# GpSimd's waits at other gathers, and layer 2 of three chunks in one accumulator of 512 columns

**Trace summary.** How to read it: one execution, slowest core, us unless ns; L and a number is a source line. 1 busy time by engine, 2 the same in 40 slices (tenths; PEclk the granted TensorE clock), 3 DMA queues, 4 the chain that set the end, 5 groups by cost and what they waited for, 6 DMA issues and landing times.

```text
span 226.7 us, 3717 instructions
## 1 busy us (share of the span) xinstructions
PE 182.1 (80%) x1568; PEld 137.9 (61%) x1568; DVE 74.8 (33%) x145; ACT 67.6 (30%) x110; POOL 99.8 (44%) x112
## 2 busy tenths in 40 slices
PE   3998397629860899869499998694989979999996
PEld 2344145318440687559486875484868659878894
DVE  4022458832610373413122334222124343421320
ACT  0685237612520161402114224021142232221112
POOL 4777174742774064737463647374716410000000
PEclk9999769985996599988769999996799999999999
DMA  5999529420572011413211114142211221000000
GB/s 156 290 386 388 211 48 335 153 59 3 106 279 46 3 32 36 98 38 73 57 35 35 35 28 105 38 83 45 46 25 38 52 57 35 16 0 3 0 0 0
DMA packets 10124, 19.68 MB, mean 87 GB/s; under 512 B 5638, under 2 KB 5770, under 8 KB 10108
## 3 DMA queue, kind: packets, MB, share of 16 engines
q1 hardware_dynamic: 6636, 12.62, 17.4%
q0 software_dynamic: 3328, 6.82, 13.1%
q10 hardware_dynamic: 144, 0.01, 0.0%
HBM read 18.00 MB, written 1.44 MB: 86 GB/s over the span
## 4 chain that ended last, share of the span: by engine, by line
PE 45%; issue 19%; another core or an unknown queue 11%; POOL 7%; DMA 7%; ACT 5%; DVE 4%; SPq 1%; POOLq 1%; DVEq 0%; ACTq 0%
PE acc L723 9%; PE acc L727 8%; PE acc L724 8%; POOL rows L373 7%; PE feat L705 5%; DMA rows<-in_emb,index 4%; PE turned L801 4%; PE turned L824 2%; ACT w1h L392 2%; PE feat L687 2%; DMA pairs<-pair_scratch 2%; PE turned L870 2%; PE turned L815 1%; DVE w0l L554 1%
## 5 line engine op out<-in xcount | busy, mean ns | idle before, releaser
L373 POOL DMA_INDIRECT rows<-in_emb,index x104 | 98.7, 949 | 81.7 <-issue 26.8
L723 PE MATMUL acc<-w1h,y_split 128*128 128x512 f32 x64 | 28.1, 440 | 0.3 <-ACT y_split L410 0.3
L727 PE MATMUL acc<-w1h,y_split 128*128 128x512 f32 x64 | 25.8, 404 | 0.0
L724 PE MATMUL acc<-w1l,y_split 128*128 128x512 f32 x64 | 25.7, 401 | 0.0
L397 ACT COPY featT<-feat 128x512 f32<-128x512 f32 x16 | 17.3, 1083 | 27.4 <-PE feat L687 14.3
L610 DVE SCALAR_TENSOR_TENSOR y_split<-turned,y_split 128x512 fp32r<-128x512 f32 x16 | 11.1, 692 | 31.9 <-ACT y_split L410 29.1
L687 PE MATMUL feat<-ident,rows 128*128 128x128 f32 x104 | 16.6, 277 | 5.0 <-DMA rows<-in_emb,index 4.7
L410 ACT ACTIVATE y_split<-turned 128x512 fp32r<-128x512 f32 x16 | 9.6, 602 | 34.6 <-PE turned L801 34.6
L723 PE MATMUL acc<-w2h,y_split 128*128 128x256 f32 x64 | 19.9, 311 | 0.0
L687 PEld LDWEIGHTS feat<-ident,rows 128*128 128x128 f32 x104 | 12.4, 141 | 11.2 <-DMA rows<-in_emb,index 7.1
L705 PE MATMUL feat<-featT 128*59 128x54 f32 x256 | 11.6, 250 | 8.9 <-ACT featT L397 4.5
(11 more groups left out here) (92 smaller groups left out, 273.9 us busy)
## 6 DMA issues: line engine op xcount, KB each, us to landing
w1r<-in_w SPq DMA_DIRECT2D x8, 512.0 KB
w2r<-in_w SPq DMA_DIRECT2D x4, 512.0 KB, 3.6
rows<-in_emb,index POOLq DMA_INDIRECT x104
w0r<-in_w_pairs SPq DMA_DIRECT2D x3, 512.0 KB
pair_scratch<-dots SPq DMA_DIRECT2D x8, 104.0 KB
top<-in_top_rows SPq DMA_DIRECT2D x1, 768.0 KB
pair_scratch<-dots SPq DMA_DIRECT2D x8, 71.5 KB
v<-in_bw SPq DMA_DIRECT2D x1, 512.0 KB
```

Source lines behind the costliest of these rows:

```text
L373: pool.indirect_dma_start(rows[:, i, :], None, table, bass.IndirectOffsetOnAxis(ap=index[:, c, i:i + 1], axis=0)).then_inc(s_gather[LOTS * ...
L723: nc.tensor.matmul(dst, ah, wh, start=first, stop=False)
L724: nc.tensor.matmul(dst, ah, wl, start=False, stop=False)
L727: return nc.tensor.matmul(dst, al, wh, start=False, stop=end)
```

**Starting point.**

| what | value |
| --- | --- |
| median of 3 runs | 226.43 us (225.78 to 227.06) |
| the profiled execution's own time | 228.53 us |
| span of its trace | 226.7 us |
| TensorE matmul busy | 182.1 us (80%) |
| TensorE weight load busy | 137.9 us (61%) |
| VectorE, ScalarE, GpSimd busy | 74.8, 67.6, 99.8 us |
| chain that ended last: TensorE / issue / another core or an unknown queue | 45% / 19% / 11% |
| mean granted TensorE clock | 0.909 |

**Reference program.**

```python
bot_out = _mlp(dense_x, [bw0, bw1, bw2], [bb0, bb1, bb2])            # 13 -> 512 -> 256 -> 128
gathered = jnp.stack([emb[t][sparse_x[:, t]] for t in range(26)], axis=1)
features = jnp.concatenate([bot_out[:, None, :], gathered], axis=1)  # 512 x 27 x 128
Z = jnp.einsum('bnd,bmd->bnm', features, features)
interact = Z[:, LI, LJ]                                              # 351 pairs
x = jnp.concatenate([bot_out, interact], axis=1)                     # 479 values
y = _mlp(x, [tw0, tw1, tw2, tw3, tw4], [tb0, tb1, tb2, tb3, tb4])    # 479 -> 1024 -> 1024 -> 512 -> 256 -> 1
# _mlp: x = relu(x @ W + b) for each layer
```

**Patch.** The waits inside GpSimd's sequence of gathers move. Before, GpSimd waits ahead of gathers 16, 21, 31, 44, 49, 57, 64, 70, 75, 83, 90, 96 and 101; after, ahead of 14, 21, 28, 33, 38, 44, 50, 56, 63, 70, 76, 82, 89, 96 and 102. The wait for the bottom network's second layer is gone; three new ones wait for the first turned lot (14), for all eight turned lots of chunk 0 (28), and for the first half of layer 0 of chunk 0 (38).

Layer 2 of chunks 0 to 2 is computed in 24 matmuls of 512 columns into one accumulator, where it was 48 of 256 columns into two. VectorE copies it out in one operation, behind the first pair operation of the next chunk; the turning of it comes after two steps of the next chunk's layer 0. For that the two accumulators swap roles from chunk to chunk. The last chunk keeps layer 2 in two halves, and the dot products of its second half take one sample at a time.

```diff
--- before.py
+++ after.py
@@ -175,7 +175,7 @@
             return feat[:, j * NB:(j + 1) * NB]
 
         def acc_of(c, half):
-            return acc[half]
+            return acc[(c + half) % 2]
 
         bottom_banks = acc + [feat_bank(2), feat_bank(3)]
 
@@ -256,18 +256,18 @@
             block_ = feat[QUAD * q:QUAD * q + FEATS, :].rearrange("n (g c) -> n c g", c=GROUP_COLS)
             return dots[HALF * h:HALF * h + FEATS, :, at:at + GROUPS], block_[:, q * FEATS:q * FEATS + COLS, :]
 
-        BOTTOM_GATE = 16
+        FIRST_LOT_GATE, LOTS_GATE, LAYER0_GATE = 14, 28, 38
 
         def layer1_gate(c):
             return HALVES * GATHERS * c + 44
 
         def layer2_gate(c):
-            return HALVES * GATHERS * c + 64
+            return HALVES * GATHERS * c + 63
 
         def dots_gate(half):
             if half < HALVES:
-                return 21 + 10 * half
-            return GATHERS * half + (23 if half % HALVES == 0 else 18)
+                return 21 + 12 * half
+            return GATHERS * half + (24 if half % HALVES == 0 else 17)
 
         block = ctx.enter_context(nc.Block())
 
@@ -350,11 +350,14 @@
             table = emb.rearrange("t v d -> (t v) d")
 
 
-
             def gate(g):
 
-                if g == BOTTOM_GATE:
-                    pool.wait_ge(s_h1, B1 // P)
+                if g == FIRST_LOT_GATE:
+                    pool.wait_ge(s_ft, 1)
+                if g == LOTS_GATE:
+                    pool.wait_ge(s_ft, HALVES * LOTS)
+                if g == LAYER0_GATE:
+                    pool.wait_ge(s_l[0], 1)
                 for half in range(HALVES * CHUNKS):
                     if g == dots_gate(half):
                         pool.wait_ge(s_z, half + 1)
@@ -362,7 +365,7 @@
                     if g == layer1_gate(c):
                         pool.wait_ge(s_t[0], 2 * c + 2)
                     if g == layer2_gate(c):
-                        pool.wait_ge(s_l[2], 2 * c + 2)
+                        pool.wait_ge(s_l[2], 2 * c + 1)
 
             def gather_lot(c, h, j):
 
@@ -489,6 +492,7 @@
                 pairs_hi(c, 0)
                 pairs_hi(c, 1)
                 if c > 0:
+                    layer2_out(c - 1, 0)
                     layer2_out(c - 1, 1)
                 pairs_hi(c, 2)
                 if c > 0:
@@ -513,7 +517,8 @@
                 if not end:
                     dots_out(c + 1, 1)
                 split_hi(1, c, 1)
-                layer2_out(c, 0)
+                if end:
+                    layer2_out(c, 0)
 
             for c in range(CHUNKS):
                 chunk(c)
@@ -587,6 +592,10 @@
 
             def copy_out(layer, c, half):
 
+                if layer == 2 and c < CHUNKS - 1:
+                    dve.wait_ge(s_l[2], 2 * c + 2)
+                    nc.vector.tensor_tensor(y_evac[:, 0, :], acc_of(c, 0)[:], bias2, ALU.add).then_inc(s_e[2], 2)
+                    return
                 if layer == 2:
                     dve.wait_ge(s_l[2], 2 * c + half + 1)
                     cols = slice(half * T2 // 2, (half + 1) * T2 // 2)
@@ -641,7 +650,7 @@
                 end = c == CHUNKS - 1
                 pairs_lo(c, 0)
                 if c > 0:
-                    copy_out(2, c - 1, 1)
+                    copy_out(2, c - 1, 0)
                 pairs_lo(c, 1)
                 pairs_lo(c, 2)
                 copy_out(0, c, 0)
@@ -668,7 +677,8 @@
                 if not end:
                     dots_out(c + 1, 1)
                 split_lo(1, c, 1)
-                copy_out(2, c, 0)
+                if end:
+                    copy_out(2, c, 0)
 
             for c in range(CHUNKS):
                 chunk(c)
@@ -694,7 +704,7 @@
                 pe.wait_ge(s_fa, 2 * half + 2)
                 pe.wait_ge(s_fd, 2 * half + 2)
                 pe.wait_ge(s_fb, half + 1)
-                (single_samples if h == 0 else sample_pairs)(h)
+                (sample_pairs if h == 1 and c < CHUNKS - 1 else single_samples)(h)
 
             def sample_pairs(h):
 
@@ -787,6 +797,18 @@
                     lo_ready = None
                     if k == T1 // P - 1:
                         ins.then_inc(s_l[2], 1)
+
+            def layer2_wide(c, ks, lo_ready=None):
+
+                for k in ks:
+                    if c == 0:
+                        pe.wait_ge(s_wl, 2 * (UPPER + k // 2 + 1))
+                    src, at = k // 4, slice((k % 4) * P, (k % 4 + 1) * P)
+                    ins = product(acc_of(c, 0)[:], yh[:, src, at], yl[:, src, at], w2h[:, k, :], w2l[:, k, :],
+                                  k == 0, k == T1 // P - 1, lo_ready)
+                    lo_ready = None
+                    if k == T1 // P - 1:
+                        ins.then_inc(s_l[2], 2)
 
             def turn(layer, c, half):
 
@@ -902,9 +924,10 @@
             def chunk(c):
                 end = c == CHUNKS - 1
                 layer0(c, 0, 0)
+                layer0(c, 0, 1)
                 if c > 0:
+                    turn2(c - 1, 0)
                     turn2(c - 1, 1)
-                layer0(c, 0, 1)
                 layer0(c, 0, 2, end=True)
                 if c > 0:
                     layer3(c - 1)
@@ -953,6 +976,12 @@
                     dots_of(c + 1, 1)
                 if c == 0:
                     pe.wait_ge(s_w3, 16)
+                if not end:
+                    layer2_wide(c, range(0, 1), hi_ready(1, c, 0))
+                    turn(1, c, 1)
+                    layer2_wide(c, range(1, 4))
+                    layer2_wide(c, range(4, 8), hi_ready(1, c, 1))
+                    return
                 layer2(c, 0, range(0, 2), hi_ready(1, c, 0))
                 turn(1, c, 1)
                 layer2(c, 0, range(2, 4))
```

**Effect.** Run time went up by 3.0%.

The changed kernel is slower: 235.04 us as the median of 10 runs (232.32 to 238.20) beside 227.50 us for the kernel before (10 runs, 225.78 to 231.56), a ratio of 1.030 with a 95% interval of 1.025 to 1.035. The ratio compares the faster executions of the two kernels alone, since some executions of either are a per cent or two slower, and the one traced here, of 236.03 us, is one of those.

A forecast was written before the change was run, and what follows sets the result against it. No engine's work was taken to bound the kernel where the change acts, but waits without a named releaser; -7.6 + 2 - 3.7 + 3 - 1.5 = -7.8 us gave 219 us, range 212 to 226.

The forecast's parts named there:

- the nameless waits: Waits of VectorE and ScalarE, with TensorE behind them, for a releaser the trace can't name; read as instruction streams being refilled.
- the wait ahead of gather 14: At the start: already met, so 21 gathers run on instead of 16; up to 6 us longer, half counted, 3 us.
- the pause at gather 38: Layer 0 of chunk 0: cuts the run of 13, so the refill falls into the pause; 7.6 us off TensorE's path.
- the pause at gather 28: Turned lots of chunk 0: cut three gathers of 1.25 us earlier, shortening ScalarE's 5.75 us wait by 3.7 us.
- a way to be slower: First run costs its full 6 us, gathers 38 to 49 hold a new refill: about 230 us; chance of slower 0.13.
- rows that come later: Behind gather 38: the six gathers held there come later, and 2 us return as waits for their rows.
- a gain of 1.5 us from the new layer 2: Chunk boundary: same TensorE time, but the copy no longer stands ahead of the next chunk's pairs; 1.5 us gained.
- refills of the instruction streams: Claimed mechanism of the waits without a releaser: back-to-back gathers hold refills up until GpSimd pauses; inferred from coinciding ends only.

**Why the forecast of a gain was wrong.**

The forecast was 219 us (212 to 226), from moved pauses in the gathers; the measured time was 235.04 us beside 227.50 us, by ratio 3.0% above the kernel before.

**The main cause.** Behind a long run of gathers TensorE's semaphore updates come late, and the engines that wait for them stand still; a wait inside GpSimd's sequence is a pause that lets them through. The new layer 2 ends earlier, and so the wait that should have stopped GpSimd at the chunk boundary was already met when GpSimd came to it. Layer 2 of chunk 0 ended at 104.73 us, where its second half had ended at 113.39, and gather 63, which waits for it, was due at 108.00. Gathers 56 to 69 and 82 to 95 became two runs of 14, and behind each TensorE stood idle, for 7.40 and 6.70 us. With that one wait (ahead of gathers 63 and 89) replaced by one that does stop GpSimd, these two idle times went, and the kernel took 1.017 times the time before (1.005 to 1.030) instead of 1.030 (1.025 to 1.035). With four fills of an unused array there instead, 4.00 us without a gather, it took 1.009 times (1.003 to 1.015), a fall that is clear of the noise. The moved waits alone, with layer 2 as it was, made no difference (1.001, 0.995 to 1.007). So the loss isn't in the new places of the waits but in what the earlier end of layer 2 does to the pauses. With the new layer 2 and all waits where they were, the median was 231.47 us beside 226.13, with runs of 13 gathers at the boundaries in the trace; those times scatter too much for an interval.

Of the 3.0%, then, 1.3 points by the one run (its interval still touches that of the changed kernel) and 2.1 by the other hang on this pause. The rest was removed by no run with the new layer 2. In the two kernels that restored the pause, the next wait (ahead of gathers 70 and 96) was met instead, 13 gathers ran on, and TensorE stood idle behind them for 4.98 and 7.87 us, or 7.36 and 7.50 us.

**Right: long runs of gathers cost time, and which wait is still a wait decides it.** The forecast tied the nameless waits to the ends of runs of gathers. The experiments bear that out. It also saw that the wait ahead of gather 14 would be met and 21 gathers run on. With that first wait put back at gather 16, VectorE's hold-up ended at 25.21 us instead of 27.38 and ScalarE's at 26.66 instead of 32.32, and the first layer 0 was copied 3.7 us earlier. The forecast had counted 3 us for this, half of 6 because the weight loads might have been the cause; that the half came near was luck, for the loads weren't what held them.

**Right, and larger than forecast: the pause at gather 38.** The forecast took 7.6 us from TensorE's wait for the first copy of layer 0. That wait went. From the copy of the dot products to that copy the kernel with the first wait put back took 10.2 us, where it was 19.1: 8.9 us won.

**Mis-sized: the pause at gather 28.** The forecast counted 3.7 us from ScalarE's wait of 5.75 us. With the first wait put back, the copy behind it did start 3.5 us earlier (46.73 for 50.21). But the five gathers that the pause lets go held back the update of the dot products that follow by 2.75 us, and their copy started only 0.5 us earlier (54.33 for 54.87). Together, +3.7, -0.5 and -8.9 make the 5.7 us by which the first copy of layer 0 came earlier; the forecast's terms up to there (-7.6, -3.7 and +3) made -8.3.

**The step that failed: checking one wait of the new list and not the others.** The same question that was asked of gather 14, whether the wait is met before GpSimd arrives, wasn't put to the waits ahead of gathers 44, 63 and 89. The wait at 44 had been met as well, so gathers 38 to 49 were a run of 12, named in the forecast only as a way to be slower. The forecast set down 2 us there, for rows that come later; 6.6 us were lost: the gain of 5.7 at layer 0 was a loss of 0.9 at the end of layer 1, with TensorE idle for 6.97 us behind the run. For the boundary the forecast counted a gain of 1.5 us from the new layer 2. A gain was there: the first copy of layer 0 of chunk 1 came 7.5 us earlier than before, 8.4 us won since layer 1. From the last copy of layer 1 of chunk 0 to that copy it was 20.0 us before, 14.5 with the moved waits alone and 11.7 with both changes, so 5.5 us came with the waits and 2.9 with the new layer 2. But the wait at 63 had been met, and within the next half layer 7.3 us were lost to the run of 14. One chunk later, at the wait at 89, the same took 5.8 us. Gather 96 then started at 175.59 instead of 170.52 us, and by the last chunk the loss was 7.5 us.

**Also wrong: the mechanism's name.** The forecast took the nameless waits for refills of the instruction streams. The profile's instruction queue moved 12 packets of 16,384 bytes in this kernel, at 43.2, 52.6, 72.7, 89.2, 98.4, 133.3, 140.1, 151.5, 182.9, 192.3, 195.8 and 216.5 us, and none of them, nor any of the four packets of 8,192 bytes that a second instruction queue moved between 49 and 173 us, lies in the waits from 18 to 32, 108 to 119 or 157 to 168 us. The Trainium skill, "Runtime: NRT & Kernel Launch", section "Instruction fetch mechanics", says that instructions are refilled in blocks of 16 KiB over a DMA queue of their own; the trace's packet size agrees, and their times acquit them. What is late is TensorE's semaphore updates. Layer 3 of chunk 0 ended at 111.30 us and its update is recorded at 119.29; ScalarE started at 119.31. VectorE's and ScalarE's own updates are punctual in the same stretches. TensorE also issues its small matmuls far more slowly while gathers are issued: 128 of them took 9.36 us with five gathers starting inside, in a kernel whose pauses let gathers go just then, and 1.92 us with none, in the kernel before.

**What the forecast could have read.** In the kernel before, the pauses ahead of gathers 49, 75 and 101 end with the dot products, so that those 128 matmuls run while GpSimd stands still. A kernel whose pauses were all made real but which let six gathers go with the dot products took about 7.6 us more for them in each of three chunks (9.36 to 9.75 us for 1.91 to 1.96). It took 1.014 times the time before (0.992 to 1.037), although no nameless wait of over 5 us was left behind the first 30 us. I conclude that a pause is worth only what TensorE does in it; no run shows this by itself.

**What stays open.** Why a gather holds back TensorE's updates and its small matmuls, and no other engine's, isn't settled; the experiments separate gathers from a busy GpSimd and no more. Nor is it known what sets in during a run: updates in its first 4 us are punctual, and two that came 8 to 11 us into a run of 14 were no more than 0.6 us late. What the rest of the 3.0% hangs on, after the one pause is restored, is read from idle times and not shown by a faster kernel. It wasn't tried whether an execution that isn't recorded shows the same. A kernel with both kinds of pause, for the long runs and for the dot products, wasn't tried either.

**What to carry to other kernels.**

A wait that is used as a pause lasts only as long as its condition is late: after any change that speeds up what it waits for, compare the time at which the condition is met with the time at which the engine arrives, for every wait on the list and in the new order of things. A pause that is restored can leave the next one met too early, as here 13 gathers ran on behind it. Where a wait has no named releaser, look up when the semaphore was raised and by whom, before giving it a name. In this kernel, stretches with many small TensorE instructions belong into pauses of the gathers: 128 of them took 1.9 us there and over 9 us among gathers.

**What was not expected of the hardware.**

TensorE's semaphore updates come late while GpSimd issues indirect gathers back to back: up to 3.3 us late in runs of 5 to 8 and 8.3 us in a run of 13 in the kernel before, and up to 8.6 us in runs of 12 to 14 and 12.7 us in a run of 21 in the changed one. In the first 4 us of a run none is over 0.03 us late in either trace. Most of what is held back in the changed kernel arrives between 2.2 and 4.8 us behind the start of the run's last gather, so 1.3 us or more behind its recorded end. The Trainium skill, "Perfetto Trace Analysis", section "DMA Instruction — SWDGE (GPSIMD)", says that the recorded end of such an instruction is the end of writing descriptors and not of moving data; the trace agrees so far as gathered rows land 3.3 to 3.6 us behind their issue in the kernel before.
